# Group order, replication points and split tiles of a two-layer feature-crossing tower

### What is the reference?

```python
# e: (1024, 39, 16), one row of 16 from each of 39 tables
z0 = einsum('bid,bjd->bdij', e, e).reshape(B, D, 39 * 39)
cur0 = relu(einsum('bdk,kl->bld', z0, W0))            # L = 128
next_h, direct0 = split(cur0, 2, axis=1)              # 64 and 64
z1 = einsum('bid,bjd->bdij', e, next_h).reshape(B, D, 39 * 64)
cur1 = relu(einsum('bdk,kl->bld', z1, W1))
z = sum(concatenate([direct0, cur1], axis=1), axis=-1)
h = concatenate([z, dense_ctx], axis=1)               # 192 + 16
h = maximum(h @ W_top1 + b_top1, 0)                   # 512
h = maximum(h @ W_top2 + b_top2, 0)                   # 256
y = h @ W_top3
```

### What does the change do?

The first layer 1 group of block 0 and the first layer 0 group of block 1 change places. Groups up to number 19 have no split tiles any more; in the kernel before groups 16 and 17 had one each, tile 3, with its low half on VectorE. The replications of groups 5 to 11 are two tiles earlier than before, those of 3, 4 and of most from 13 to 27 one or more tiles later. The reductions of `direct0` and `cur1` are placed behind other products, the last piece of W1's low half goes ahead of the split of the rows behind product 10, and most gathers of block 3's rows wait for one product less.

```diff
 GROUPS = (
-    (0, 0, 0), (0, 0, 1), (1, 0, 0), (0, 1, 0), (0, 1, 1), (1, 0, 1), (1, 0, 2), (1, 0, 3), (1, 0, 4),
+    (0, 0, 0), (0, 0, 1), (0, 1, 0), (1, 0, 0), (0, 1, 1), (1, 0, 1), (1, 0, 2), (1, 0, 3), (1, 0, 4),
@@ def split_of(g):
     if layer == 0 or b < 2:
         return []
-    by = "v" if g < 20 else "p"
-    first = 3 if by == "v" else 2
+    if g < 20:
+        return []
     if part == PAIRS - 1:
-        return [(first, 3, by)] * (first < 3) + [(3, 4, "f")]
-    return [(first, 4, by)]
+        return [(2, 3, "p"), (3, 4, "f")]
+    return [(2, 4, "p")]
@@
-REP_AT = {(0, 1): 2}
-for n in range(3, N):
-    REP_AT[(n - 1, 0) if n < 14 else (12, 2) if n == 14 else (n - 2, 1)] = n
+REP_AT = {(2, 0): 2, (2, 1): 3, (3, 1): 4, (11, 0): 12, (12, 1): 13, (12, 3): 14, (13, 2): 15, (14, 2): 16, (15, 3): 17, (17, 0): 18, (18, 0): 19, (18, 3): 20, (19, 2): 21, (24, 3): 26, (25, 2): 27, (22, 3): 24, (23, 3): 25, (20, 2): 22, (21, 2): 23}
+for n in (*range(5, 12), *range(28, N)):
+    REP_AT[(n - 2, 1 if n > 15 else 2)] = n
@@ GATHER_AFTER
-    (10, 11, 12, 13, 14, 14, 15, 16, 17, 18),
+    (10, 11, 11, 12, 13, 14, 14, 15, 16, 17),
@@
-DIRECT_AFTER = {6: 0, 8: 1, 16: 2, 23: 3, 30: 4}
-CUR_AFTER = {11: 0, 18: 1, 25: 2, 32: 3}
-LOW_W1_AFTER = {5: 0, 6: 1, 7: 2, 8: 3, 10: 4}
+DIRECT_AFTER = {12: 0, 13: 1, 19: 2, 25: 3, 31: 4}
+CUR_AFTER = {14: 0, 18: 1, 27: 2, 32: 3}
+LOW_W1_AFTER = {5: 0, 6: 1, 7: 2, 8: 3, 9: 4}
```

### What does the profiler show before the change?

How to read it: one execution, slowest core, us unless ns; L and a number is a source line. 1 busy time by engine, 2 the same in 40 slices (tenths; PEclk the granted TensorE clock), 3 DMA queues, 4 the chain that set the end, 5 groups by cost and what they waited for, 6 DMA issues and landing times.

```text
span 152.1 us, 1337 instructions; the slowest of 8 cores (148.1 to 152.1 us)
## 1 busy us (share of the span) xinstructions
PE 127.4 (84%) x503; PEld 69.5 (46%) x503; DVE 92.3 (61%) x108; ACT 32.9 (22%) x54; POOL 68.1 (45%) x57
## 2 busy tenths in 40 slices
PE   0080689499999779974999999698999999999984
PEld 0020357386676443541444345244543554556572
DVE  0007351347997875399755589976766697966140
ACT  3000100901101100320300264223022823323031
POOL 0677440244544257352534766066006825767000
PEclk9999556779999999999699999999999999999999
DMA  4882837300000001000000000000000000000000
GB/s 27 222 238 50 250 116 126 128 4 9 4 4 2 2 6 8 9 2 2 4 4 4 4 0 0 0 0 4 0 0 0 0 0 0 0 0 4 0 2 0
DMA packets 3996, 4.71 MB, mean 31 GB/s; under 512 B 1611, under 2 KB 2524, under 8 KB 3990
## 3 DMA queue, kind: packets, MB, share of 16 engines
q1 hardware_dynamic: 2710, 4.30, 10.7%
q0 software_dynamic: 1280, 0.33, 3.0%
HBM read 4.63 MB, written 0.00 MB: 30 GB/s over the span
## 4 chain that ended last, share of the span: by engine, by line
PE 39%; DVE 10%; issue 2%; ACT 2%; DVEq 0%
PE acc L534 23%; DVE z L367 6%; PE acc L552 3%; PE acc L550 3%; PE acc L551 3%; PE rep L491 2%; PE rep L476 2%; PE acc L582 1%; DVE parts L346 1%; PE rep L576 1%; DVE top_cur L421 1%; DVE top_dir L386 1%; ACT z_high L287 1%; PE acc L547 1%; DVE z_high L381 0%
## 5 line engine op out<-in xcount | busy, mean ns | idle before, releaser
L534 PE MATMUL acc<-z,w_sb 128*128 128x256 f32 (+4 forms) x214 | 84.7, 524 | 0.0
L367 DVE TENSOR_TENSOR z<-rep,hidden 128x1024 f32<-128x1024 f32 x40 | 47.4, 1216 | 22.4 <-PE rep L491 10.4
L253 POOL DMA_INDIRECT gathered<-table,rows_at x40 | 40.2, 1004 | 45.6 <-DVE z L367 33.7
L534 PEld LDWEIGHTS acc<-z,w_sb 128*128 128x128 f32 (+2 forms) x214 | 40.5, 202 | 20.7 <-issue 13.4
L270 POOL TENSOR_TENSOR z_low<-z,z_high 128x1024 fp32r<-128x1024 f32 (+1 forms) x13 | 27.8, 2135 | 26.6 <-ACT z_high L287 26.5
L287 ACT ACTIVATE z_high<-z 128x1024 fp32r<-128x1024 f32 (+1 forms) x18 | 15.3, 865 | 53.4 <-DVE z L367 53.4
L367 DVE TENSOR_TENSOR z<-rep,x_copies 117x1024 f32<-117x1024 f32 (+2 forms) x16 | 16.9, 1087 | 14.6 <-PE rep L437 5.5
L550 PE MATMUL acc<-z_high,w_high 128*128 128x512 f32 x25 | 16.2, 649 | 0.0
L559 PE MATMUL rep<-sel_half_sb 128*128 128x512 bf16 x8 | 3.6, 631 | 8.2 <-DMA sel_half_sb<-sel_half 8.2
L552 PE MATMUL acc<-z_low,w_high 128*128 128x512 f32 x25 | 9.8, 394 | 0.0
L551 PE MATMUL acc<-z_high,w_low 128*128 128x512 f32 x25 | 9.8, 392 | 0.0
(11 more groups left out here) (49 smaller groups left out, 68.4 us busy)
## 6 DMA issues: line engine op xcount, KB each, us to landing
w_sb<-w SPq DMA_DIRECT2D x5, 256.0 KB
gathered<-table,rows_at POOLq DMA_INDIRECT x40
sel_half_sb<-sel_half SPq DMA_DIRECT2D x1, 512.0 KB, 6.5
wt_sb<-wt SPq DMA_DIRECT2D x1, 512.0 KB
w_sb<-w_a SPq DMA_DIRECT2D x1, 409.5 KB
w_t<-w_b SPq DMA_DIRECT2D x1, 409.5 KB
sel_sb<-sel SPq DMA_DIRECT2D x1, 256.0 KB
wt_cur<-wt SPq DMA_DIRECT2D x1, 256.0 KB
```

What stands on the lines that cost most here:

```text
L253: pool.indirect_dma_start(out=gathered[:, q, turn, :], out_offset=None, in_=table, in_offset=bass.IndirectOffsetOnAxis(ap=rows_at[:, q, tu ...
L367: nc.vector.tensor_tensor(z[0:rows, g % NZ, a:e, 0:width], rep[0:rows, a:e, 0:width], over_tiles(other, e - a), ALU.mult).then_inc(prod_do ...
L534: last = nc.tensor.matmul(out, w, z[0:k, slot, j, 0:width], start=(part == 0 and j == whole[0]), stop=(final and not split and j == whole[ ...
```

### How long did it take before?

| | |
|---|---|
| time, median of 3 | 153.75 us (153.29 to 154.19) |
| the profiled execution | 153.93 us, span of its slowest core 152.1 us |
| spans of its cores | 148.1 to 152.1 us |
| granted TensorE clock, mean of a core | 0.943 to 0.989 |
| PE busy | 127.4 us (84%), 503 matmuls |
| DVE busy | 92.3 us (61%) |
| ACT busy | 32.9 us (22%) |
| POOL busy | 68.1 us (45%) |
| span in stretches: | |
| 60 to 70 us | PE 8.96, DVE 6.60, clock 1.00 |
| 70 to 80 us | PE 7.96, DVE 7.31, clock 0.83 |
| 90 to 100 us | PE 8.70, DVE 9.80, clock 1.00 |
| 110 to 120 us | PE 10.00, DVE 6.81, clock 1.00 |

### Did it help?

New time over old: 0.9426, so faster.

The changed kernel takes 144.93 us (median of 4, 144.48 to 145.21) against 153.83 us for the kernel before in the same comparison. The ratio is 0.9426, with a 95% interval of 0.9401 to 0.9451. That is 8.9 us less; the forecast was 146.8 us with a range of 143.3 to 150.5 us. The ratios in this document leave out executions in which one die ran longer whatever the kernel, the medians do not.

A forecast was written before the change was run, and what follows sets the result against it. TensorE bounds the kernel; about 6 us of waits and 1.65 us or more of clock, against 0.35 us for fp32 tiles and about 1 us for late products, net about 7 us: 146.8 us, range 143.3 to 150.5 us.

The forecast's parts named there:

- TensorE bounds, and its waits ahead of replications are what can be had: TensorE waits ahead of replications between 26 and 107 us: 9.9 us in all, 8.6 us reachable, about 6 us removed.
- The wait ahead of group 18: TensorE's 2.04 us wait ahead of group 18's replication was to fall to about 0.5 us, with VectorE's queue lighter.
- The clock comes back with the longest wait: Behind the 2.04 us wait four matmul records ran at half clock; 1.65 us and some more were to come back.
- Nothing certain comes: In the opening, the 1.97 us wait was to become about 1.3 us plus a new one of about 0.5 us.
- those that nearly vanish: The other TensorE waits behind 50 us, besides group 18's, 4.6 us together, were to nearly vanish.
- What stands against it, 1.35 us: Costs set against the gain: 0.35 us for two tiles in fp32 and about 1 us for products starting late.
- Two tiles in fp32: Two TensorE tiles at 0.86 us each instead of three matmuls of 0.23 us, costing 0.35 us together.
- Products that start late: VectorE products whose high and low halves arrive just after TensorE wants them, costing about 1 us.
- The slower side: Late replications delay products and low halves at every group from 16 on, clock falls again: 155.5 us; slower had chance 0.07.

### Why was the prediction right, and the step that missed?

**The main cause.** The kernel became 8.9 us faster (153.83 to 144.93 us) because TensorE, which bounds it, waits less and runs less at half clock: on the slowest core its waits behind the first microseconds of matmuls fell from 8.8 to 3.6 us, and the clock missing from full speed between 20 and 80 us fell, by the profile's rows, from 6.2 to 2.2 us. In the opening these rows are only rough: a core that showed full clock there needed 31.2 us for the stretch up to block 2's first replication without its waits, the one that showed 0.78 needed 31.8 us. No single part of the change did this. Taken out of the changed kernel one at a time, the later replications are worth 3.3 us (148.20 us without them), the lighter VectorE work ahead of the low halves 4.5 us (149.45 us), and the new opening (the order of two early groups and the replications of groups 2 to 11) 2.5 us (147.45 us). Set against the kernel before in each comparison, by the ratios, they are 2.9, 3.4 and 2.4 us, 8.7 us together, about what the change brought. The new places of the gathers of block 3's rows were not taken out, so their share is not known.

That the later replications and the lighter VectorE work need each other is seen behind block 2's first replication, on cores whose clock stayed full from 64 to 80 us. From there to the end they took 98.7 to 98.8 us in the kernel before, 96.8 to 97.2 us with the later replications alone put into it, 96.9 to 97.3 us in the changed kernel with only the later replications taken out, and 93.8 to 94.1 us in the changed kernel: each alone brings 1.4 to 2.0 us, both 4.6 us or more. With either missing, TensorE waits 1.1 to 2.2 us near 70 us for what VectorE makes behind its row split. The later replications alone, in the kernel before, brought 2.1 us by the medians (154.12 to 152.06 us) and 2.5 us by the ratio.

**TensorE bounds, and its waits ahead of replications are what can be had: right.** The forecast took 8.6 us of waits as reachable and about 6 us as removed by the tiles that now run ahead of the waiting replication. The whole fell by 5.2 us with 1.3 us of new waits in it, so 6.5 us went away. Placed late in the old kernel alone, though, the replications brought only 1.6% (152.06 us against 154.12 us): TensorE then waited 2.17 us for the low half of a split tile, which VectorE made behind the row split, a sum and the next product. The forecast took the low half (0.67 us) as work that VectorE is spared ahead of that replication; that TensorE itself would wait 2.17 us for it, were it left in, was not in the forecast. With the split tiles alone put back, the changed kernel took 146.55 us, with waits of 1.25 and 0.47 us for low halves.

**The wait ahead of group 18 falls from 2.04 us to about 0.5 us: it fell to nothing.** This was right in kind and 0.5 us too careful.

**The clock comes back with the longest wait: right, and sized at 1.65 us and some.** Moving that one replication back to its old place made a wait of 1.81 us and cost 3.6 us in all (3.3 us by the ratios); the clock from 64 to 80 us was 0.89 in six of eight cores, which is 1.8 us missing. In the kernel before, the six cores whose clock fell took 100.1 to 100.5 us behind block 2's first replication and the two others 98.7 to 98.8 us, so the fall was worth about 1.6 us there. Half speed is the 1.2 GHz level and full speed the 2.4 GHz level. The Trainium skill, "TensorE: Matmul & The Clock Gate", Part 1 on the clock gate, names these two states and ties them to how busy the array has recently been. The trace agrees with the two states by records of 0.84 us and of 0.43 us for the same fp32 matmul. The slow ones stand behind a wait of 2.04 us, but two cores that waited 2.02 us kept the full clock, so the length of the wait alone does not settle it.

**"Nothing certain comes" of the opening: this step missed.** The forecast set a wait of 1.97 us against new ones of 1.3 and 0.5 us, and the waits came so (1.32 and 0.62 us). It also had the wait of 0.91 us ahead of block 2 among those that nearly vanish, and it did. What it put at nothing is the rate of the matmuls between them. On the slowest core the stretch from the first matmul on embedding rows to block 2's first replication fell from 36.2 to 33.7 us; 1.1 of these 2.5 us are the waits, and 1.4 us are records that ran faster, as block 1's first replication with 1.03 us instead of 1.87 us. On the eight cores the stretch took 34.3 to 36.5 us before and 32.4 to 33.7 us after. With the old order and the old early replications put back the kernel lost 2.5 us, and the traces show it in this stretch alone. The 1.4 us are most of what lay between the forecast of 146.8 us and the measured 144.93 us. Why the full rate comes sooner with the new opening no run shows.

**What stands against it, 1.35 us: the size was right.** Two tiles in fp32 cost 0.35 us by the record lengths of the trace before. Products that start late were to cost about 1 us, and the new waits for halves behind 80 us are 0.39 us (for GpSimd's low half, which started after two gathers of 0.94 us each) and 0.91 us (for the folded half behind VectorE's row split), 1.3 us together. The slower side, late halves at every group from 16 on, did not come about: only these two groups waited.

### What carries over to other kernels?

When an in-order engine waits for another, look at the whole queue of the engine that it waits for: moving the waiting instruction helps only until the next one that needs something from the same queue, so shorten that queue in the same step. Price a wait of TensorE by what the clock does behind it as well as by its length; here one more wait of 1.8 us cost 3.3 to 3.6 us, and two of 1.25 and 0.47 us cost 1.6 us. A granted clock is best checked against the length of the same records on another core. Judge such a change by the slowest core, and look at how many cores lost their clock, not only at one.

### What did the runs show of the hardware that was not expected?

The fall of the clock is not the same on all cores that wait alike. In the kernel before, cores 1 and 2 of one execution (spans and mean clock):

```profile
core 1: 152.1 us, clock 0.944
core 2: 148.1 us, clock 0.965
```

The wait ahead of group 18 was 2.04 us on core 1 and 2.02 us on core 2. Behind it core 1 ran four records in 3.37 us. The timeline of PE of core 2:

```profile
70.01 1.04 PE L476 MATMUL rep<-x_parts,sel_sb 128*128 128x512 bf16 x4 [2.02 <-DVE z L367]
70.88 1.88 PE L534 MATMUL acc<-z,w_sb 128*128 128x512 f32 x4
```

In two variants waits of 1.08 to 1.32 us and of 1.25 us near 68 us left all eight cores at full clock from 64 to 80 us. Waits of 1.81 to 2.26 us there lowered it in six, six, three and two of the eight cores of four kernels, each in one execution: the kernel before, the changed kernel with one replication moved back, the kernel before with the later replications alone, and the changed kernel with split tiles and old sums. What decides between two cores that wait alike is not shown. As the slowest core sets the time, two unlucky cores are enough: in the last of these kernels they were 2.2 us or more behind the other six.

An operation of VectorE took three times as long beside one of GpSimd. After the change, row split 4 on VectorE and a low half on GpSimd:

```profile
84.94 0.44 DVE L344 TENSOR_TENSOR gathered<-gathered,parts 128x160 f32<-128x160 f32 x1
...
85.75 1.34 DVE L348 TENSOR_TENSOR parts<-gathered,parts 128x160 bf16<-128x160 f32 x1
```

```profile
85.45 1.41 POOL L270 TENSOR_TENSOR z_low<-z,z_high 128x512 fp32r<-128x512 f32 x1 [0.74 <-ACT z_high L287]
```

The step at line 348 takes 0.42 and 0.43 us in the two other row splits of 160 columns, but 1.33 to 1.34 us here on all eight cores, and ended 0.23 us after GpSimd's operation (87.09 and 86.86 us). The Trainium skill, "GPSIMD Engine Reference", in its table of specifications, says that the two engines share their interfaces to SBUF and that VectorE's instructions with two SBUF inputs contend there; this one has two. The trace fits: the step at line 344, with two such inputs as well but between two operations of GpSimd, took 0.44 us. The slow step stands in the row split that the folded half of group 22 waits for, so some of that new 0.91 us may be due to it; no run separates the two.
